# A third buffer for a batch's keys, loaded three batches ahead, in the attention of a fused four-layer kernel

## The chip, the cores and the metric

The kernel runs on one core of a Trainium2 chip. Its engines are TensorE (PE), VectorE (DVE), ScalarE (ACT), GpSimd (POOL) and SyncE (SP), which here only issues transfers. The metric is device time in microseconds. Before the change three runs gave 1250.69, 1258.85 and 1259.64 us, a median of 1258.85.

## The reference

Tokens `x` [32, 32, 512] in f32 go through four residual layers: `x = x + layer(x)`.

- Layers 0 to 2: a matrix picked by a batch's condition, a dense layer with a picked low-rank adapter, and a picked 512 x 512 matrix.
- Layer 3: grouped-query attention with a paged cache.

```python
q = einsum('bsd,ed->bse', x, Wq)        # 32 query heads of 128
k = einsum('bsd,ed->bse', x, Wk)        # 8 key heads
v = einsum('bsd,ed->bse', x, Wv)
q, k = rope(rmsnorm(q)), rope(rmsnorm(k))
kc = k_cache[block_table]               # 16 pages of 32 keys a batch
vc = v_cache[block_table]
scores = where(valid, q @ [kc, k] * SCALE, -1e30)
o = softmax(scores) @ [vc, v]
x = x + o @ Wo
```

There are 32 batches of 32 tokens. A batch has 512 cached and 32 new keys for each of 8 key heads, and each key head serves 4 query heads.

## The kernel before, in words

The program has two parts. `stage_layers` computes layers 0 to 2. `stage_project_attend_output` computes layer 3: the projections (8 key heads x 8 tiles of tokens, the results stored to scratch tensors `q_d`, `k_d`, `v_d` in HBM), the attention, and the output product with `Wo`. Every engine has its own written order of instructions, and they meet only at semaphores.

The attention works in units. A unit is one key head of one batch: its 4 query heads x 32 tokens are the 128 rows. There are 32 x 8 = 256 units; four units are a group, whose output is copied from PSUM to `ost` by one ACT instruction (L1577). For unit n:

- ACT rounds the keys, `k_hi` (L1487), seven units ahead of PE (`EARLY`); POOL computes `k_lo`, the rest (L1052).
- DVE splits the queries of a group the same way, `q_hi` (L1259) and `q_lo` (L1265), two groups ahead: the queries of batch b + 1 are first touched when PE begins batch b.
- PE computes scores in three passes four units ahead (`AHEAD`). DVE adds the mask and takes the extreme (L1240), ACT takes the exponential (L1464), PE transposes, DVE copies (`keep`, L1292), PE multiplies by the values (L1111, and L1116 for the new ones).

Keys, queries and values of a batch have two buffers each: `kT`, `q` and `vc` with `vd`, chosen by the batch's number modulo 2. PE, DVE, POOL and ACT each run a loop whose body is two batches (`UNROLL` = 16 units), and ACT also issues six of a batch's 16 value pages.

SP issues everything else. Its function `batches` has, for batch b, in this order: one register load of the 16 page numbers of batch b + 2 (`pages_of`, L576); waits until the queries and keys of batch b are split; the queries (L583), the new keys (L584) and 16 key pages (L590) of batch b + 2; a wait until batch b is multiplied (`valued`); the new values (L837) and ten value pages (L598) of batch b + 2; a wait for the group's output, and its store (L922). L925 is its loop. An instruction that computes an address is named ISA or REGISTER_ALU in the order of instructions, and FUSED_REGOPS, ALU_OP or MOVE in the trace.

The work tiles of the projections (`sq`, `ta`, `tb`, `qn`, `qst`, `vst`, 40192 bytes a partition at `at_work`) lie idle during the attention until the output product takes that room over.

## Time and profile before

| | us |
|---|---|
| three runs | 1250.69, 1258.85, 1259.64 |
| median | 1258.85 |
| the profiled execution's own time | 1246.46 |
| its span | 1244.4 |
| granted TensorE clock, mean | 0.986 |

One execution was taken by the hardware profiler; all rows below are from it. The span runs from the first to the last instruction, and the execution's time is 2.1 us longer. The stages follow one another: layers 0 to 2 until about 110 us, projections until about 440, attention until about 1050, output product until the end. A start time is counted from the start of the span. Busy time of PE includes modelled ends. "A <- B" in a table of waits says that A's engine stood idle until B ended.

### The profile page before, as it was taken

What the parts mean: (1) busy time and instruction counts of PE and PEld (TensorE: products, weight loads), DVE (VectorE), ACT (ScalarE), POOL (GpSimd) and SP (SyncE); (2) the same over time, 40 slices, a digit from 0 to 9 for tenths busy, and PEclk for the clock granted to TensorE, in tenths of its full rate; (3) what the DMA queues carried; (4) which work ended last, traced back from release to release, by engine and by line L of the source; (5) the groups of instructions that cost most, each with busy time, mean ns of one, the idle gap of its engine ahead of it and who ended that gap; (6) DMA issues with size and microseconds to landing.
All of it is one profiled execution on the core that took longest, in us unless ns stands there. A gap on an engine that the chain in (4) does not pass through costs nothing.

```text
span 1244.4 us, 28172 instructions
## 1 busy us (share of the span) xinstructions
PE 1184.6 (95%) x8010; PEld 1039.6 (84%) x8010; DVE 825.2 (66%) x1748; ACT 680.1 (55%) x1581; POOL 725.5 (58%) x567
## 2 busy tenths in 40 slices
PE   7986899999999999999999999999999997799998
PEld 5633788888888889899999999999999986588887
DVE  7575667778676877777877777777777776422221
ACT  4164344444443477677777777777777775421121
POOL 1200889999999965555555555555555563144443
PEclk9998899999999999999999999999999999799999
DMA  9265744344535589999999999999999996777774
GB/s 349 102 205 168 220 128 108 108 138 127 139 87 146 153 225 284 284 291 301 278 290 291 278 296 291 283 310 281 298 296 267 290 314 233 239 207 223 207 226 121
DMA packets 253871, 282.59 MB, mean 227 GB/s; under 512 B 56037, under 2 KB 208613, under 8 KB 253830
## 3 DMA queue, kind: packets, MB, share of 16 engines
q1 hardware_dynamic: 244758, 257.44, 70.4%
q10 hardware_dynamic: 9072, 24.65, 6.9%
q8 instruction: 20, 0.33, 0.1%
q14 instruction: 21, 0.17, 0.0%
HBM read 235.74 MB, written 46.27 MB: 227 GB/s over the span
## 4 chain that ended last, share of the span: by engine, by line
POOL 34%; issue 22%; PE 13%; SPq 13%; DMA 6%; DVE 2%; ACT 1%; POOLq 1%; ACTq 0%; DVEq 0%
POOL att_k_lo L1052 16%; SPq L590 6%; POOL prj_rstd L1040 6%; POOL prj_qn L1044 5%; PE pa_pair L107 4%; PE pa_pair L108 4%; PE pa_pair L109 4%; POOL prj_ta L1034 4%; SPq L598 3%; POOL prj_rs L1038 2%; DMA all_wo<-in_wo_t 2%; SPq L576 2%; DMA all_room_a<-inv_scratch 1%; DMA inv_scratch<-att_invT 1%; DVE out_wo_lo L1379 1%
## 5 line engine op out<-in xcount | busy, mean ns | idle before, releaser
L1240 DVE CUSTOM_DVE_ANT_1 att_neg<-att_mask,pa_pair 128x576 f32<-128x576 f32 x256 | 192.8, 754 | 119.7 <-PE pa_pair L109 116.8
L1464 ACT ACTIVATE att_prob<-att_neg,att_nmax 128x544 f32<-128x544 f32 x256 | 191.4, 748 | 112.2 <-DVE att_nmax L1240 106.0
L1052 POOL TENSOR_TENSOR att_k_lo<-att_kT,att_k_hi 128x544 fp32r<-128x544 f32 x128 | 174.4, 1363 | 125.8 <-ACT att_k_hi L1487 125.8
L1052 POOL TENSOR_TENSOR att_k_lo<-all_room_a,att_k_hi 128x544 fp32r<-128x544 f32 x124 | 168.0, 1357 | 128.2 <-ACT att_k_hi L1487 128.2
L1292 DVE COPY att_pT<-pa_pt 128x512 f32<-128x512 f32 x256 | 175.9, 687 | 31.8 <-PE pa_pt L1092 31.8
L107 PE MATMUL pa_pair<-prj_wt_hi,early_xT_lo 128*128 128x512 f32 (+1 forms) x512 | 180.3, 352 | 8.8 <-DVE prj_wt_lo L1302 8.8
L108 PE MATMUL pa_pair<-prj_wt_lo,early_xT_hi 128*128 128x512 f32 (+1 forms) x512 | 174.7, 341 | 0.0
L109 PE MATMUL pa_pair<-prj_wt_hi,early_xT_hi 128*128 128x512 f32 (+1 forms) x512 | 173.1, 338 | 0.0
L107 PE MATMUL pa_pair<-att_k_hi,att_q_lo 128*128 128x288 f32 (+1 forms) x512 | 168.5, 329 | 1.1 <-POOL att_k_lo L1052 1.1
L1092 PE MATMUL pa_pt<-all_ident,att_prob 128*128 128x128 f32 x1024 | 153.6, 272 | 4.7 <-ACT att_prob L1464 4.6
L1092 PEld LDWEIGHTS pa_pt<-all_ident,att_prob 128*128 128x128 f32 x1024 | 120.9, 140 | 38.5 <-issue 22.7
L1066 POOL TENSOR_TENSOR all_room_a<-all_room_a 128x1024 f32<-128x1024 f32 x32 | 78.2, 2445 | 121.7 <-DMA all_room_a<-inv_scratch 121.7
L109 PE MATMUL pa_pair<-att_k_hi,att_q_hi 128*128 128x288 f32 (+1 forms) x512 | 147.3, 288 | 0.0
L108 PE MATMUL pa_pair<-att_k_lo,att_q_hi 128*128 128x288 f32 (+1 forms) x512 | 147.3, 288 | 0.0
L1111 PE MATMUL pa_pair<-att_pT,att_vc 128*128 128x128 f32 x1024 | 136.8, 277 | 1.6 <-DVE att_pT L1292 0.9
L1111 PE MATMUL pa_pair<-att_pT,all_room_b 128*128 128x128 f32 x1024 | 135.6, 275 | 1.8 <-ACT prj_qst L1528 0.9
L1498 ACT ACTIVATE prj_sq<-pa_pair 128x512 f32<-128x512 f32 x64 | 38.3, 599 | 174.1 <-PE pa_pair L109 174.1
L1111 PEld LDWEIGHTS pa_pair<-att_pT,att_vc 128*128 128x128 f32 x1024 | 125.6, 193 | 2.5 <-DVE att_pT L1292 1.1
L1111 PEld LDWEIGHTS pa_pair<-att_pT,all_room_b 128*128 128x128 f32 x1024 | 124.4, 192 | 2.7 <-issue 2.1
L1395 DVE TENSOR_TENSOR out_o_lo<-all_room_a,out_o_hi 128x1024 fp32r<-128x1024 f32 x32 | 40.2, 1257 | 116.8 <-ACT out_o_hi L1548 116.8
L107 PEld LDWEIGHTS pa_pair<-prj_wt_hi,early_xT_lo 128*128 128x128 f32 x512 | 98.0, 191 | 20.8 <-DVE prj_wt_lo L1302 9.0
L1034 POOL TENSOR_TENSOR prj_ta<-prj_ta,prj_tb 128x640 f32<-128x640 f32 x64 | 101.3, 1583 | 21.3 <-DVE prj_tb L1342 21.2
(146 smaller groups left out, 2629.8 us busy)
## 6 DMA issues: line engine op xcount, KB each, us to landing
all_room_a<-in_k_cache_t SPq DMA_DIRECT2D x256, 128.0 KB, 3.5
att_kT<-in_k_cache_t SPq DMA_DIRECT2D x256, 128.0 KB, 3.6
all_room_b<-in_L_cond_v_cache SPq DMA_DIRECT2D x166, 128.0 KB, 3.6
att_vc<-in_L_cond_v_cache SPq DMA_DIRECT2D x160, 128.0 KB, 3.8
q_scratch<-prj_qst SPq DMA_DIRECT2D x64, 256.0 KB
o_scratch<-att_ost SPq DMA_DIRECT2D x32, 512.0 KB, 5.6
all_room_a<-o_scratch SPq DMA_DIRECT2D x32, 512.0 KB, 3.6
all_room_a<-inv_scratch SPq DMA_DIRECT2D x32, 512.0 KB, 5.4
```

The costliest lines, as they stand in the source:

```text
L107: pe.matmul(out, w_lo, x_hi, start=first, stop=False)
L108: pe.matmul(out, w_hi, x_lo, start=False, stop=False)
L109: return pe.matmul(out, w_hi, x_hi, start=False, stop=last)
L590: eng.dma_start(tile[:, j].rearrange("p h t -> p (h t)"), k_pages[bass.ds(page, 1)].rearrange("a d x -> (a d) x")).then_inc(sem, 16)
L1034: g.tensor_tensor(ta[s][:], ta[s][:], tb[s][:], ALU.add).then_inc(pool_step, 1)
L1052: g.tensor_tensor(k_lo[j % SPLITS][:], kT[j // HK % 2][:, :, j % HK, :], f32(k_hi[j % SPLITS][:]), ALU.subtract).then_inc(k_split, 1)
L1066: g.tensor_tensor(o_n[s], o_n[s], inv_rows[s], ALU.mult).then_inc(o_scaled, 1)
L1092: t = pe.transpose(bank[:, c * P:(c + 1) * P], p[:, c * P:(c + 1) * P], ident[:])
L1111: pe.matmul(o, vc[s][:, c, cols], pT[j % 2][:, c, :], start=(c == 0 and j % GROUP == 0), stop=False)
L1240: v.tensor_tensor_reduce(halves[0], halves[1], ps[j % 2][:, :, 0:KA], 1.0, 3.0e38, ALU.add, ALU.min, nmax[j % 2][:]).then_inc(maxed, 1)
L1292: v.tensor_copy(pT[j % 2][:], pt[bank_of(j)][:].rearrange("p (c q) -> p c q", c=NCH)).then_inc(kept, 1)
L1464: act.activation(prob[j // GROUP % 2][:, j % GROUP, :], neg[j % 2][:, 0:KEYS], ACT.Exp, bias=nmax[j % 2][:, 0:1], scale=-1.0, accum_out=to ...
```

## The change

Four things:

- A third key buffer `kT2` is placed at `at_work`, in the projections' work room. Keys go to buffer b modulo 3, with three semaphores `k_in`; queries and values keep two buffers.
- SP loads the keys of batch 2 before its loop. In the loop, batch b issues queries and values of batch b + 2 and keys of batch b + 3. So queries and new keys are issued by two functions, and the page numbers are read in two register loads: ten numbers for the values of b + 2, then 16 for the keys of b + 3.
- All attention loops have bodies of six batches, since six is a multiple of 2 and 3: five turns on PE, DVE, ACT and POOL, and the last two batches written out as before. SP's loop makes four turns, and its last six batches are written out.
- Semaphore values are computed from `round_of`.

```diff
-def load_new_keys(eng, q_d, k_d, b, q, tile, q_sem, sem):
-    eng.dma_start(q[:], q_d[bass.ds(b, 1)]...).then_inc(q_sem, 16)
+def load_queries(eng, q_d, b, tile, sem):
+    eng.dma_start(tile[:], q_d[bass.ds(b, 1)]...).then_inc(sem, 16)
+
+def load_new_key(eng, k_d, b, tile, sem):
     eng.dma_start(tile[:, NPP]..., k_d[bass.ds(b, 1)]...).then_inc(sem, 16)
...
-    UNROLL = 2 * HK
+    BATCHES = 6
+    UNROLL, TAIL = BATCHES * HK, 2 * HK
+    LOOPS = (B * HK - TAIL) // UNROLL
+    K_SLOTS = 3
...
-        kT = [kT0, free.sb("kT1", [P, PG, HK, PS])]
+        kT = [kT0, free.sb("kT1", [P, PG, HK, PS]), Region(nc, "att", at_work, WORK).sb("kT2", [P, PG, HK, PS])]
...
+        def round_of(it, batch, slots):
+            return it * (BATCHES // slots) + batch // slots + 1
...
+                pages2 = pages_of(nc, table, 2, 0, NPP, mybir.EngineType.SP)
+                load_keys(sp, 2, 2, pages2)
+
                 def batches(it, tail):
-                    for slot in range(2):
-                        b = it * 2 + slot
-                        if not tail:
-                            pages = pages_of(nc, table, b + 2, 0, NPP, mybir.EngineType.SP)
-                            sp.wait_ge(q_split, (b + 1) * HK)
+                    for batch in range(BATCHES):
+                        b, slot = it * BATCHES + batch, batch % 2
+                        pages = pages_of(nc, table, b + 2, 0, NPP - ACT_PAGES, mybir.EngineType.SP)
+                        sp.wait_ge(q_split, (b + 1) * HK)
+                        load_queries(sp, q_d, b + 2, q[slot], q_in[slot])
+                        if not (tail and batch == BATCHES - 1):
+                            key_pages = pages_of(nc, table, b + K_SLOTS, 0, NPP, mybir.EngineType.SP)
                             sp.wait_ge(k_split, (b + 1) * HK)
-                            load_keys(sp, b + 2, slot, pages)
-                            sp.wait_ge(valued, (b + 1) * HK)
-                            load_values(sp, b + 2, slot, pages)
+                            load_keys(sp, b + K_SLOTS, batch % K_SLOTS, key_pages)
+                        sp.wait_ge(valued, (b + 1) * HK)
+                        load_values(sp, b + 2, slot, pages)
                         sp.wait_ge(o_staged, (b + 1) * (HK // GROUP) + 2)
...
-                with sp.Fori(0, B // 2 - 1) as it:
+                with sp.Fori(0, LOOPS - 1) as it:
                     batches(it, False)
+                batches(LOOPS - 1, True)
...
-                with pe.Fori(0, B // 2 - 1) as it:
+                with pe.Fori(0, LOOPS) as it:
                     for j in range(UNROLL):
                         unit(it, j, False)
-                for j in range(UNROLL):
-                    unit(B // 2 - 1, j, True)
+                for j in range(TAIL):
+                    unit(LOOPS, j, True)
...
                     if j % HK == 0:
-                        act.wait_ge(k_in[j // HK % 2], (it + j // UNROLL + 1) * 16 * PG)
-                    act.activation(k_hi[j % SPLITS][:], kT[j // HK % 2][:, :, j % HK, :], ACT.Copy).then_inc(k_hi_done, 1)
+                        act.wait_ge(k_in[j // HK % K_SLOTS], round_of(it, j // HK, K_SLOTS) * 16 * PG)
+                    act.activation(k_hi[j % SPLITS][:], kT[j // HK % K_SLOTS][:, :, j % HK, :], ACT.Copy).then_inc(k_hi_done, 1)
```

The order of instructions on SP, first place: from the store of a batch's output to the first key page of the next batch in the loop. Before:

```order
L922 ISA [waits pa_o_staged]
L922 DMA o_scratch<-att_ost_2487 128x1024
L576 ISA
L576 TENSOR_LOAD all_table
L916 REGISTER_ALU
L583 ISA [waits pa_k_split,pa_q_split]
L583 DMA att_q_2455<-q_scratch 128x1024
L584 ISA
L584 DMA att_kT_2454<-k_scratch 128x256
```

And now, where L938 is the store, L583 the queries and L588 the new keys:

```order
L938 ISA [waits pa_o_staged]
L938 DMA o_scratch<-att_ost_2488 128x1024
L576 TENSOR_LOAD all_table
L929 REGISTER_ALU
L583 ISA [waits pa_q_split]
L583 DMA att_q_2456<-q_scratch 128x1024
L576 ISA
L576 TENSOR_LOAD all_table
L588 ISA [waits pa_k_split]
L588 DMA att_kT_2454<-k_scratch 128x256
```

A second register load with its address instruction stands between the queries and the keys.

Second place, also on SP: the new values and value pages of the loop's first batch. Before:

```order
L837 DMA att_vd_2478<-v_scratch 128x2x128 [waits pa_valued]
L598 DMA all_room_b<-in_L_cond_v_cache 32x1024 x10
L921 ISA
```

And now (L848 and L602 are the same lines of code):

```order
L848 ISA [waits pa_valued]
L848 DMA att_vd_2479<-v_scratch 128x2x128
L602 ISA
L602 DMA all_room_b<-in_L_cond_v_cache 32x1024
L602 ISA
L602 DMA all_room_b<-in_L_cond_v_cache 32x1024
L602 ISA
L602 DMA all_room_b<-in_L_cond_v_cache 32x1024
```

Each of the ten value pages now has an address instruction of its own, as each key page has before and after.

## Rows read from the trace of the kernel before

**Rows 1.** The page: busy time in us, share of the span and instructions of each engine.

```profile
PE 1184.6 (95%) x8010; PEld 1039.6 (84%) x8010; DVE 825.2 (66%) x1748; ACT 680.1 (55%) x1581; POOL 725.5 (58%) x567
```

**Rows 2.** SP's waits from 445 to 1015: who, for whom, total us, times, longest.

```profile
SPq L837 <- PE pa_pair L1116: 2.0, 2, 1.7
```

**Rows 3.** The chain of waits from 902 to 924, shares of the window by line.

```profile
by line: SPq L590 35.1%; SPq L598 21.2%; SPq L576 18.5%; issue 17.1%; SPq L583 3.8%; SPq L584 3.6%; SPq L922 2.0%; SPq L837 1.9%; SPq L916 0.4%; SPq L921 0.2%; SPq L917 0.2%
```

**Rows 4.** Timeline of SP's transfers: start, us, line, operation, tiles, count.

```profile
446.10 9.69 SPq L590 DMA_DIRECT2D all_room_a<-in_k_cache_t  x16
457.54 0.39 SPq L837 DMA_DIRECT2D att_vd<-v_scratch  x1
...
707.56 4.60 SPq L598 DMA_DIRECT2D att_vc<-in_L_cond_v_cache  x10
...
809.01 0.35 SPq L583 DMA_DIRECT2D att_q<-q_scratch  x1
810.06 8.36 SPq L590 DMA_DIRECT2D att_kT<-in_k_cache_t  x16
818.51 0.38 SPq L837 DMA_DIRECT2D att_vd<-v_scratch  x1
...
998.90 0.35 SPq L583 DMA_DIRECT2D att_q<-q_scratch  x1
1009.00 0.38 SPq L837 DMA_DIRECT2D att_vd<-v_scratch  x1
```

**Rows 5.** ACT's output copies from 448 to 496 and from 1028: ns, first and last start.

```profile
L1577 ACT ACTIVATE att_ost<-pa_pair x6: 597/598/598, 448.3 to 494.8; 128x512 f32<-128x512 f32 x6
L1577 ACT ACTIVATE att_ost<-pa_pair x3: 597/598/601, 1028.3 to 1050.3; 128x512 f32<-128x512 f32 x3
```

**Rows 6.** ACT's waits in the whole span: total us, times, longest.

```profile
ACT att_k_hi L1487 <- DMA all_room_a<-in_k_cache_t: 16.3, 12, 2.5
ACT att_k_hi L1487 <- DMA att_kT<-in_k_cache_t: 6.8, 8, 1.4
```

**Rows 7.** Register loads: SP's in the loop, before it, ACT's under a query transfer.

```profile
L576 SPq TENSOR_LOAD <-all_table x29: 972/2147/2631, 463.6 to 997.6; - x29
L576 SPq TENSOR_LOAD <-all_table x1: 1176/1176/1176, 443.1 to 443.1; - x1
L576 ACTq TENSOR_LOAD <-all_table x2: 283/285/287, 467.1 to 470.0; - x2
```

**Rows 8.** Lines 590, 598 and 925 on SP: ns min/median/max, first and last start.

```profile
L590 SPq DMA_DIRECT2D att_kT<-in_k_cache_t x240: 332/333/1013, 467.5 to 1008.2; - x120
L598 SPq DMA_DIRECT2D att_vc<-in_L_cond_v_cache x150: 365/371/810, 477.7 to 1014.1; - x150
L925 SPq ALU_OP  x14: 41/41/43, 483.3 to 978.8; - x14
L925 SPq FUSED_REGOPS  x14: 78/78/83, 483.7 to 979.2; - x14
```

**Rows 9.** Landing: queries (all, then the last one), and by issue from 445 to 1015.

```profile
DMA to landing us min/median/max: 3.9/5.1/7.3
DMA to landing us min/median/max: 7.3/7.3/7.3
all_room_a<-in_k_cache_t SPq DMA_DIRECT2D x240, 128.0 KB, 3.6
```

**Rows 10.** Timeline of DVE where it first splits the queries of batch 31.

```profile
1010.05 0.42 DVE L1259 CAST att_q_hi<-att_q 128x512 fp32r<-128x512 f32 x1
1011.86 0.76 DVE L1240 CUSTOM_DVE_ANT_1 att_neg<-att_mask,pa_pair 128x576 f32<-128x576 f32 x1 [1.40 <-PE pa_pair L109]
```

**Rows 11.** Windows (busy us, PE clock, DMA share, GB/s), and DMA queues from 490 to 1010.

```profile
700.00:720.00 20.00, 19.52 (x158) 18.29 (x157) 14.93 (x34) 14.78 (x37) 11.53 (x9) 1.00 0.99 290
...
q1 hardware_dynamic: 95971, 129.13, 85.7%
q10 hardware_dynamic: 7834, 21.40, 14.5%
```

More of the change, by code:

```diff
@@ L747, in stage_project_attend_output @@
         lens_ready = m.sem("lens_ready")
-        k_in = [m.sem(f"k_in{i}") for i in range(2)]
+        k_in = [m.sem(f"k_in{i}") for i in range(K_SLOTS)]
         q_in = [m.sem(f"q_in{i}") for i in range(2)]
@@ L1057, in _ @@
                     split(j, j)
-                with pool.Fori(1, B // 2) as it:
+                with pool.Fori(1, LOOPS) as it:
                     for j in range(UNROLL):
                         split(j, it * UNROLL + j)
+                for j in range(TAIL):
+                    split(j, LOOPS * UNROLL + j)
                 def output(it, i):
@@ L1172, in unit @@
                     n = it * UNROLL + j
-                    b = it * 2 + j // HK
+                    slot, uses = j // HK % 2, round_of(it, j // HK, 2)
                     group = it * (UNROLL // GROUP) + j // GROUP
-                    late = tail and j + 2 >= UNROLL
+                    late = tail and j + 2 >= TAIL
                     if j % GROUP == 0:
@@ L1179, in unit @@
                     if j % HK == 0:
-                        pe.wait_ge(v_in[j // HK], (it + 1) * (PG - ACT_PAGES) * 16)
-                        pe.wait_ge(v_act_in[j // HK], (it + 1) * ACT_PAGES * 16)
+                        pe.wait_ge(v_in[slot], uses * (PG - ACT_PAGES) * 16)
+                        pe.wait_ge(v_act_in[slot], uses * ACT_PAGES * 16)
                     values(j, n)
-                    if not (tail and j + AHEAD >= UNROLL):
+                    if not (tail and j + AHEAD >= TAIL):
                         pe.wait_ge(maxed, n + 3)
@@ L1403, in unit @@
                     group = it * (UNROLL // GROUP) + g
-                    if not (tail and j + 3 >= UNROLL):
-                        minimum(j + 3, n + 3, it * 2 + (j + 3) // HK)
-                    if not (tail and j + 1 >= UNROLL):
+                    if not (tail and j + 3 >= TAIL):
+                        minimum(j + 3, n + 3, it * BATCHES + (j + 3) // HK)
+                    if not (tail and j + 1 >= TAIL):
                         keep(j + 1, n + 1)
-                    if not (tail and g >= UNROLL // GROUP):
+                    if not (tail and g >= TAIL // GROUP):
                         if j % GROUP == 0:
@@ L1423, in unit @@
                         dve.wait_ge(maxed, n + 4)
-                        make_mask(it * 2 + 2 + j // HK, j // HK)
-                with dve.Fori(0, B // 2 - 1) as it:
+                        make_mask(it * BATCHES + 2 + j // HK, j // HK % 2)
+                with dve.Fori(0, LOOPS) as it:
                     for j in range(UNROLL):
                         unit(it, j, False)
-                for j in range(UNROLL):
-                    unit(B // 2 - 1, j, True)
+                for j in range(TAIL):
+                    unit(LOOPS, j, True)
                 for c in range(FIRST_GROUPS, 3 * FIRST_GROUPS):
@@ L1556, in unit @@
                         keep_new(j, group)
-                    if not (tail and j + 3 >= UNROLL):
-                        exps(j + 3, n + 3, it * 2 + (j + 3) // HK, group + (j % GROUP + 3) // GROUP)
-                    if not (tail and j + EARLY >= UNROLL):
+                    if not (tail and j + 3 >= TAIL):
+                        exps(j + 3, n + 3, it * BATCHES + (j + 3) // HK, group + (j % GROUP + 3) // GROUP)
+                    if not (tail and j + EARLY >= TAIL):
                         split_k(j + EARLY, n + EARLY, it)
@@ L1562, in unit @@
                     if i < ACT_PAGES and not (tail and ahead >= 2):
-                        page, = pages_of(nc, table, it * 2 + ahead, NPP - ACT_PAGES + i, 1, mybir.EngineType.Activation)
+                        page, = pages_of(nc, table, it * BATCHES + ahead, NPP - ACT_PAGES + i, 1, mybir.EngineType.Activation)
                         load_value_page(act, inp, vc[ahead % 2], NPP - ACT_PAGES + i, page, v_act_in[ahead % 2])
@@ L1575, in unit @@
                         if g % 2 == 0:
[L1576 to L1577 removed]
+                            act.wait_ge(o_stored[j // HK % 2], round_of(it, j // HK, 2) * 16)
+                        act.activation(ost[j // HK % 2][:, g % 2 * GROUP:(g % 2 + 1) * GROUP, :],
                                        po[g % 2][:].rearrange("p (h q) -> p h q", h=GROUP), ACT.Copy).then_inc(o_staged, 1)
[L1580 removed]
+                with act.Fori(0, LOOPS) as it:
                     for j in range(UNROLL):
                         unit(it, j, False)
[L1583 to L1584 removed]
+                for j in range(TAIL):
+                    unit(LOOPS, j, True)
                 for c in range(FIRST_GROUPS, 3 * FIRST_GROUPS):
```

21 lines of the change are left out of this document (9 added, 12 removed).

## The prediction, made before the changed kernel ran

> **What bounds the kernel now.** The page comes first [rows 1]: PE is busy for 95% of the span. That is no verdict, because the page says its matmul ends are modelled, and SyncE (SP), which only issues transfers, is not in the busy table at all. So I asked next who waits for whom. From 445 to 1015 us SP waited 2.0 us in total, in two waits, although its code waits three times in each of 30 batches [rows 2]. In the window of one late batch the chain of waits runs through SP alone, from its register load over the key pages to the value pages [rows 3]. The timeline of SP's transfers shows why: it issues one after the other, and batch follows batch without a pause [rows 4]. The new values of batch 0 are issued at 457.54 and those of batch 29 at 1009.00, so SP takes 551.46 / 29 = 19.02 us a batch.
>
> The other side is the pace of the units. The first six copies of a group's output are 46.5 us apart in five steps, 9.30 us a group or 18.6 a batch; the 62nd of the 64 starts at 1028.3, so over the whole it is 580.0 / 61 = 9.51 a group, 19.02 a batch [rows 5]. That is SP's pace. The difference is 61 x 0.21 = 12.7 us, and it enters where ACT waits for keys: 20 waits, 23.1 us, the longest 2.5 [rows 6]. I read it so: PE could go at 18.6 us a batch, SP can feed it only every 19.02, and the keys are the tile with the earliest need.
>
> **The change on SP, per batch.** The transfers are the same in number and size, except that the keys come one batch earlier. But SP, which never rests, gets more instructions.
>
> 1. *A second register load.* Before, 16 page numbers served keys and values. Now ten are read for the values (page b + 2) and, behind the queries' transfer, 16 for the keys (page b + 3). A load of 16 takes 0.97 to 2.63 us, median 2.15; outside this loop, with no output store just issued, it took 1.18 [rows 7]. ACT's loads of one number take 0.283 and 0.287 while SP's query transfer is in flight, 0.6 and 3.5 us after its issue at 466.45 [rows 7]; so I take the query transfer as harmless and the new load at 1.1, plus 0.1 for the address instruction: +1.2. Bounds 1.07 and 2.25.
> 2. *The first load reads ten numbers instead of 16.* From 0.285 for one and 0.97 for 16, a number costs 0.046, so 0.3 is the least that is saved. If the short load always escaped what makes most loads slow, it would take 0.7 instead of 2.15, about 1.4 less. I take -0.5, nearer to the small end, since the load still stands right behind the output store.
> 3. *Address instructions for the value pages.* Before, a value page reused what its key page had computed. Sixteen key pages with their address instructions take 8.36 us at best, (8.36 - 0.33) / 15 = 0.54 each, of which the transfer instruction is 0.33; ten value pages without take 4.60, (4.60 - 0.37) / 9 = 0.47, of which 0.37 [rows 4, 8]. The rest is 0.20 against 0.10, so +0.10 a page, +1.0 a batch, and +0.1 for the new values.
> 4. *Loop turns.* A turn costs SP 0.4 us (L925's instructions from 483.3 to 483.8, less the 0.1 of the address step that the other batch has) [rows 8]: one in two batches before, one in six now, -0.13.
>
> Sum: 19.02 + 1.2 - 0.5 + 1.0 + 0.1 - 0.13 = **20.7 us a batch**. With the bounds of the two loads it is 19.02 + 1.07 - 1.4 + 1.1 - 0.13 = 19.66 and 19.02 + 2.25 - 0.3 + 1.1 - 0.13 = 21.94.
>
> The Trainium skill, page "Runtime: NRT & Kernel Launch", section "Instruction fetch mechanics", puts a register load at about 200 ns a register, for registers filled from HBM. For this table in SBUF the trace disagrees (16 in 0.97 at best). By that figure the new load would cost 3.3, the first would lose 1.2, the batch would take 22.1 us, and the kernel about 1336 in an estimate from the page.
>
> **From the batch to the end.** SP starts the stage at 443.1 in both. Now the keys of batch 2 come first, with a load of 1.18, their new part and 16 pages (9.7 in the first batch [rows 4]): about 11.5. With the short load, without a store ahead, the queries of batch 2 are issued at 455.6. Those of batch 31 are then issued at 455.6 + 29 x 20.7 = 1055.9 and land 5.1 later (median [rows 9]): 1061.0. Who needs them? DVE splits them at 1010.05, and its idle time behind that is 1.40 [rows 10], so they may land at 1011.45 without cost. Before they landed at 998.9 + 7.3 = 1006.2, with 5 us to spare. So the split, and PE behind it, comes 1061.0 - 1011.45 = **49.5 us later**. The keys are no longer what is late; the queries are next. The values follow the query issue by about 18 us and 4 more to land, with 23 to their use, so they are barely in time; they would cost the same pace, not more.
>
> Even at an unchanged 19.02 a batch, the last queries would land at 455.6 + 551.6 + 5.1 = 1012.3, 1 us too late: the third buffer moves the deadline from the keys to the queries, but cannot make SP's row of issues shorter.
>
> Small terms: ACT's key waits vanish in the last two batches (-1). Loop bodies are three times as long: +3, explained at the third rival. ACT's six value pages, PE, DVE and POOL have the same work; their fewer loop turns lie inside 2 us of new slack a batch. After batch 29 both versions store, fetch the weights and finish alike.
>
> Total: 49.5 - 1 + 3 = +51.5 on the profiled execution's 1246.5, so 1298. The median of the three runs is 12.4 above the profiled execution and the lowest 4.2 above, so I put half of the 12 on top: **1304**.
>
> **Rivals.**
>
> *Transfers set the pace (no change).* The 16 DMA engines are shown busy for 0.99 of this stage [rows 11]. SP's long issues and slow loads would then be push-back of a full queue. A batch put together from the shortest rows [rows 4, 7] takes 9.50 from the queries to the new values (809.01 to 818.51), 4.60 for the value pages and 0.97 for the load; with about 0.5 for the new values, 0.6 for the store and 0.4 for address steps that is 16.6. So up to 2.4 us of 19.02 may be push-back; the 1.7 us of new instructions would eat into it and the bytes would keep 19.0. Time 1247 to 1259. The Trainium skill, page "DMA: Bandwidth & Descriptors", section "Issuing engines are not separate DMA queues", points this way: the sequencer's share of a transfer is usually small beside the transfer itself. Against it in the trace: 0.33 us is by far the commonest issue, and a page lands 3.6 us after its issue at the median [rows 8, 9], where a full queue would hold it longer and longer. Chance 0.08.
>
> *The keys in time (faster).* The same 2.4 us, but as a collision that the new order avoids: 16.6 + 1.07 for the second load - 0.27 for the shorter first one + 1.1 for step 3 - 0.07 for the turns = 18.4, under the 18.6 of the units. Then PE sets the pace, the 12.7 us fall away, 1 us comes back for the late first queries, and the time is 1235 in the profile. It decides at 18.6 us on SP. No row shows a run of batches without long issues. Chance 0.05.
>
> *Code that no longer stays (slower than my sum).* In the attention the trace has no fetch of instructions from 490 to 1010 us: only the two data queues are listed [rows 11]. All loop bodies are now three times as long. A turn may have to fetch its first piece and wait, and SP has three such turns with nothing to hide them. A page takes 3.6 us to land [rows 9], and a fetch is smaller, so up to 3 us a turn, 9 in all; I took +1 each. With 3 us each and the load at its upper bound: 1320 to 1345. The Trainium skill, same page on the runtime, same section, says that a branch to a target outside the window of two pages waits for a fetch; the trace does not show such a branch. Chance 0.15.
>
> The forecast keeps 0.72.
>
> **Range.** Low: 19.66 a batch lands the last queries at 455.6 + 570.1 + 5.1 = 1030.8, +19.4, so 1265 with the -1. High: 21.94 gives 455.6 + 636.3 + 5.1 - 1011.45 = +85.5, with 9 of fetches 1340, and 1345 with part of the distance to the runs. The two rivals without a loss are left out (0.13). A difference of 1% (12.6 us) is about what a measurement of this kernel can tell from none; it is reached from 19.5 us a batch on (29 x 19.5 + 460.7 - 1011.45 = 14.8, less the small terms). Faster by over 1%: 0.04. Within 1%: 0.08. Slower by over 1%: 0.88.
>
> **What would show it.** In the new profile: SP still without waits, 20.7 us from one batch's new values to the next; the load behind the queries near 1.1 and the ten-number load near 1.5; value pages at 0.57 each; no ACT wait for keys; instead DVE idle before the split of the queries (or PE before the values), once a batch, and output copies 10.3 us apart. The forecast is wrong if SP waits for `k_split`, `q_split` or `valued` in most batches, which would mean it has time left, or if the issues shrink with the distance between them.

## The result, and the profile after

The changed kernel takes 1328.2 us at the median of four runs (1327.05 to 1331.97), the kernel before 1256.4 beside it; the ratio is 1.057 [1.052, 1.062]. The forecast was 1304 in a range from 1265 to 1345, slower at 0.88. So the sign held and the size was 24 us short. The profiled execution took 1328.51 us, its span is 1326.4, so 82.0 us more than the profiled execution before.

First, does SP still never wait? The waits of SP's queue from 445 to 1090 us (total us, times, longest), the answer to [rows 2]:

```profile
SPq L848 <- PE pa_pair L1136: 1.1, 4, 0.3
```

It waits 1.1 us in thirty batches, so it still sets the pace, and with nothing to spare. The rows of its new values, key loads and value pages give the pace and the prices (ns min/median/max, first and last start), the answer to [rows 4, 7, 8]:

```profile
L848 SPq DMA_DIRECT2D att_vd<-v_scratch x29: 383/434/1952, 467.5 to 1073.3; - x29
...
L576 SPq TENSOR_LOAD <-all_table x59: 962/987/2018, 454.8 to 1081.0; - x59
...
L602 SPq DMA_DIRECT2D all_room_b<-in_L_cond_v_cache x150: 315/320/1367, 468.4 to 1080.2; - x150
...
L602 SPq DMA_DIRECT2D att_vc<-in_L_cond_v_cache x150: 315/326/1580, 490.0 to 1089.8; - x150
...
L594 SPq DMA_DIRECT2D att_kT<-in_k_cache_t x319: 332/333/1648, 444.9 to 1072.9; - x160
```

From batch 0 to batch 28 the new values are 605.8 us apart: 21.64 a batch, where I had 20.7 and the kernel before 19.02. The minima and medians of the pages are as before, or lower; the maxima are not: 1648 ns for a key page was 1013, 1580 for a value page 810.

The chain of waits in a window of 22 us late in the attention, the answer to [rows 3], is again SP's alone:

```profile
by line: SPq L594 36.2%; SPq L602 19.7%; issue 17.7%; SPq L576 16.3%; SPq L848 3.8%; SPq L588 3.3%; SPq L938 1.8%; SPq L583 1.6%; SPq L941 0.4%; SPq L937 0.2%
```

The timeline of SP's transfers over two batches (start, us, line, tiles, count) shows how uneven the same piece of work is:

```profile
939.80 9.15 SPq L594 DMA_DIRECT2D att_kT<-in_k_cache_t  x16
949.04 0.39 SPq L848 DMA_DIRECT2D att_vd<-v_scratch  x1
949.62 6.76 SPq L602 DMA_DIRECT2D all_room_b<-in_L_cond_v_cache  x10
...
959.25 0.36 SPq L583 DMA_DIRECT2D att_q<-q_scratch  x1
...
970.34 0.80 SPq L848 DMA_DIRECT2D att_vd<-v_scratch  x1
971.32 5.33 SPq L602 DMA_DIRECT2D att_vc<-in_L_cond_v_cache  x10
```

Ten value pages take 6.76 and 5.33 us here; in [rows 4] they took 4.60.

Who waits now? DVE's and PE's rows of the list of waits, the answer to [rows 6]. There is no row of ACT waiting for keys left:

```profile
DVE att_q_hi L1279 <- DMA all_q<-q_scratch: 43.5, 14, 5.1
DVE att_q_hi L1279 <- DMA att_q<-q_scratch: 40.4, 11, 5.9
...
PE pa_pair L1131 <- DMA all_room_b<-in_L_cond_v_cache: 18.0, 10, 3.0
```

The queries are late in 25 batches, by 83.9 us in all, and the value pages in ten more places, by 18.0. The timeline of DVE where it splits the queries of batch 31, the answer to [rows 10]:

```profile
1088.21 0.43 DVE L1279 CAST att_q_hi<-att_q 128x512 fp32r<-128x512 f32 x1 [5.90 <-DMA att_q<-q_scratch]
```

It was 1010.05 before: 78.2 of the 82.0 us are there.

Last, what the queues moved from 490 to 1060 us (packets, MB, share of the 16 engines), the answer to [rows 11]:

```profile
q1 hardware_dynamic: 91579, 124.23, 75.2%
q10 hardware_dynamic: 7585, 20.72, 13.0%
q8 instruction: 39, 0.64, 0.5%
q14 instruction: 68, 0.56, 0.4%
```

The two instruction queues were not in [rows 11] at all. And a turn of SP's loop, here from the chain around 846 us (start, us, what), costs ten times what it did:

```profile
846.22 0.04 SPq L941
846.27 4.10 issue
850.37 0.08 SPq L941
850.45 0.04 issue
850.49 0.96 SPq L576
```

The three turns stand still for 3.50, 5.18 and 4.10 us, the last of them between two instructions of the same line. In each of the three, q14 fetches a piece of 8 KB, and SP goes on 1.3 to 1.7 us after that fetch began; so I take the pause for a wait for code.

The granted TensorE clock has a mean of 0.97 over the attention (445 to 1090 us), where it was 1.00 before (445 to 1010). Since SP waits for PE for 1.1 us in all, I do not put the pace down to it.

**Where SP's 21.64 us go.** From the trace's records of SP between the new values of batch 0 and of batch 28, divided by 28:

| kernel | period | 30 transfer issues | over 0.8 us, of 840 | register loads | turns, standing still | all other |
|---|---|---|---|---|---|---|
| before | 19.07 | 11.75 | 14 | 2.11 | 0 | 5.21 |
| changed | 21.64 | 12.71 | 49 | 2.60 | 0.46 | 5.87 |
| six_but_not_sp | 20.34 | 12.87 | 47 | 2.22 | 0 | 5.25 |
| bodies_of_six | 20.63 | 12.79 | 46 | 1.99 | 0.76 | 5.09 |
| pe_code_of_two | 20.71 | 11.74 | 19 | 2.55 | 0.55 | 5.87 |
| two_buffers_in_new_code | 21.32 | 11.97 | 47 | 2.97 | 0.48 | 5.90 |
| load_twice | 20.24 | 11.56 | 15 | 3.38 | 0 | 5.30 |
| load_twice_own_addresses | 20.37 | 11.03 | 17 | 3.23 | 0 | 6.11 |
| third_buffer_relieved | 20.17 | 11.83 | 31 | 1.94 | 0.54 | 5.87 |

(Before is 19.07 here and 19.02 in [rows 4], which count one batch more. Turns of the short loop, 0.4 us each, are in "all other".) Compared with before, the changed kernel pays 0.49 for loads, 0.46 for turns, 0.66 for other instructions, and 0.96 for transfer issues whose number has not changed. The last is what I had no term for.

### The profile page after: what moved, and what is told of

Same layout as the page of the kernel before. It is cut to its first block, busy times and chain, and to the rows that moved or that the text cites. A ratio compares the mean times of both kernels' runs of the same rounds, so it can differ in the third digit from the quotient of the medians.

```text
span 1326.4 us, 28182 instructions
## 1 busy us (share of the span) xinstructions
PE 1214.0 (92%) x8010; PEld 1059.6 (80%) x8010; DVE 833.0 (63%) x1748; ACT 678.2 (51%) x1581; POOL 729.9 (55%) x567
## 4 chain that ended last, share of the span: by engine, by line
PE 35%; SPq 34%; issue 9%; DMA 8%; DVE 3%; POOL 1%; ACT 1%; DVEq 0%; POOLq 0%; ACTq 0%
SPq L594 14%; SPq L602 10%; PE pa_pair L107 9%; PE pa_pair L108 9%; PE pa_pair L109 9%; SPq L576 5%; PE pa_pair L1131 3%; PE pa_pair L1182 2%; DMA all_room_a<-inv_scratch 2%; DMA all_wo<-in_wo_t 2%; SPq L848 1%; POOL all_room_a L1086 1%; DVE out_o_lo L1415 1%; PE pa_pt L1112 1%; SPq L938 1%
## 5 line engine op out<-in xcount | busy, mean ns | idle before, releaser
L1070 POOL TENSOR_TENSOR att_k_lo<-att_kT,att_k_hi 128x544 fp32r<-128x544 f32 x168 | 230.3, 1371 | 214.6 <-ACT att_k_hi L1507 213.9
L1131 PE MATMUL pa_pair<-att_pT,all_room_b 128*128 128x128 f32 x1024 | 142.7, 284 | 40.8 <-DMA all_room_b<-in_L_cond_v_cache 18.0
L1070 POOL TENSOR_TENSOR att_k_lo<-all_room_a,att_k_hi 128x544 fp32r<-128x544 f32 x84 | 116.2, 1386 | 112.0 <-ACT att_k_hi L1507 111.5
L1131 PEld LDWEIGHTS pa_pair<-att_pT,all_room_b 128*128 128x128 f32 x1024 | 129.6, 198 | 46.4 <-issue 31.6
L1112 PE MATMUL pa_pt<-all_ident,att_prob 128*128 128x128 f32 x1024 | 158.1, 278 | 3.6 <-ACT att_prob L1484 3.6
L1131 PE MATMUL pa_pair<-att_pT,att_vc 128*128 128x128 f32 x1024 | 141.3, 282 | 21.7 <-DVE att_pT L1312 15.7
L1112 PEld LDWEIGHTS pa_pt<-all_ident,att_prob 128*128 128x128 f32 x1024 | 124.4, 144 | 37.5 <-issue 19.4
L1131 PEld LDWEIGHTS pa_pair<-att_pT,att_vc 128*128 128x128 f32 x1024 | 128.5, 197 | 26.6 <-DVE att_pT L1312 19.1
L1415 DVE TENSOR_TENSOR out_o_lo<-all_room_a,out_o_hi 128x1024 fp32r<-128x1024 f32 x32 | 43.9, 1373 | 117.9 <-ACT out_o_hi L1568 117.8
L107 PE MATMUL pa_pair<-out_wo_hi,out_o_lo 128*128 128x512 f32 x256 | 103.9, 406 | 14.9 <-DVE out_wo_lo L1399 7.4
L1052 POOL TENSOR_TENSOR prj_ta<-prj_ta,prj_tb 128x640 f32<-128x640 f32 x64 | 101.1, 1580 | 22.3 <-DVE prj_tb L1362 22.2
```

What stands on the lines that cost most here:

```text
L107: pe.matmul(out, w_lo, x_hi, start=first, stop=False)
L1052: g.tensor_tensor(ta[s][:], ta[s][:], tb[s][:], ALU.add).then_inc(pool_step, 1)
L1070: g.tensor_tensor(k_lo[j % SPLITS][:], kT[j // HK % K_SLOTS][:, :, j % HK, :], f32(k_hi[j % SPLITS][:]), ALU.subtract).then_inc(k_split, 1)
L1112: t = pe.transpose(bank[:, c * P:(c + 1) * P], p[:, c * P:(c + 1) * P], ident[:])
L1131: pe.matmul(o, vc[s][:, c, cols], pT[j % 2][:, c, :], start=(c == 0 and j % GROUP == 0), stop=False)
```

## The experiments

Twelve kernels, each against the kernel before on the same chip. Ratios are of such pairs, with 95% intervals. The code excerpts are shortened: lines between those shown, and lines that only follow from them, are left out.

**One part alone: the second load.** In the kernel before, all 16 numbers of the next batch are read again behind the queries' transfer (and its issue comes ahead of the new keys'); the key pages use the second set, the value pages still share the addresses.

```
 sp.wait_ge(k_split, (b + 1) * HK)
+load_queries(sp, q_d, b + 2, q[slot], q_in[slot])
+key_pages = pages_of(nc, table, b + 2, 0, NPP, mybir.EngineType.SP)
-load_keys(sp, b + 2, slot, pages)
+load_keys(sp, b + 2, slot, key_pages)
+pages = [pages[0], *key_pages[1:]]
```

> The kernel before, with one register load more in a batch: the 16 page numbers are read behind the output's store, as before, and again behind the queries' transfer; nothing else. Theory SP (the row of SP's instructions sets the pace of the attention, 19.07 us a batch, and whatever is added to it comes out at the end): the new load takes 0.98 us as in the trace of the changed kernel, with 0.1 around it, so 29 x 1.08 = 31 us more, ratio 1.025. Rival T (the transfers set the pace, SP's issues only reflect their queue): 0, ratio 1.000.

Measured: 1285.7 us, ratio 1.020 [1.016, 1.025]. SP's line of its new values runs from 457.4 to 1043.3, 29 batches of 20.20 us, +1.18 over before. And the cost goes where the theory puts it, to ACT waiting for keys, 58.8 us where [rows 6] have 23.1:

```profile
ACT att_k_hi L1495 <- DMA all_room_a<-in_k_cache_t: 34.7, 14, 4.6
...
ACT att_k_hi L1495 <- DMA att_kT<-in_k_cache_t: 24.1, 14, 2.8
```

One instruction of about 1.2 us on an engine that by the busy rows does nothing made the kernel 2% slower: SP was the bound, and the transfers (99% busy) were not. The ratio is a little under the expected 1.025, whose rival was 1.000.

**The load moved, not doubled.** As above, but the first load is unused and falls away.

```
+load_queries(sp, q_d, b + 2, q[slot], q_in[slot])
+pages = pages_of(nc, table, b + 2, 0, NPP, mybir.EngineType.SP)
 load_keys(sp, b + 2, slot, pages)
```

> The kernel before, with its one register load a batch moved from behind the output's store to behind the queries' transfer. Theory SP: the load takes 0.98 instead of 2.11 us, SP needs 17.95 us a batch, less than the 18.6 of the units, so SP begins to wait for the splits and the keys come in time: 12.7 us less, ratio 0.990. Rival T: 0, ratio 1.000.

Measured: 1249.1 us, ratio 0.993 [0.988, 0.998]. The load did not become short there:

```profile
L576 SPq TENSOR_LOAD <-all_table x30: 1192/1957/2870, 444.2 to 993.3; - x30
```

So it is not its place behind the queries that spares a load, but, as I read it, the time since the output store (tested below): with the first load gone, the query transfer comes earlier (at 728.81, for a store at 728.07) and the loads behind such query transfers still start within 1.6 us of the store. In the changed kernel the ten-number load takes up that stretch, and the one of 16 comes after it. The ratio came out near the expected 0.990 all the same, but not by the expected way. The period is 18.83 for 19.07, of which 0.09 is in the loads (2.02 for 2.11) and 0.23 in shorter issues (11.52 for 11.75); why the issues are shorter is open.

**The address instructions.** load_twice, and the value pages compute their own addresses too, from the first load.

```
-pages = [pages[0], *key_pages[1:]]
```

> The kernel before, with the second register load and with the value pages addressed from the first load, the key pages from the second, as in the changed kernel (but 16 numbers in both, two key buffers, bodies of two batches). Theory SP with the prediction's step 3 (+1.0 to 1.1 us a batch for the address instructions): 29 x 2.1 = 61 us, ratio 1.049. If an address instruction costs only what it shows by itself (issues of value pages got shorter by 0.05 in the changed kernel, so the pitch grows by 0.04 a page) it is 29 x 1.6 = 46 us, ratio 1.037. Rival T: 0.

Measured: 1293.8 us, ratio 1.028 [1.021, 1.034]; from 458.7 to 1049.8 it is 20.38 a batch, +0.18 over load_twice (+0.13 from batch 0 to 28). The new instructions are there, ten a batch, but the issues of the value pages became shorter. First load_twice, then this kernel:

```profile
L602 SPq DMA_DIRECT2D all_room_b<-in_L_cond_v_cache x150: 331/370/704, 457.9 to 1028.7; - x150
...
L602 SPq DMA_DIRECT2D att_vc<-in_L_cond_v_cache x150: 335/370/968, 479.3 to 1048.1; - x150
```

```profile
L602 SPq DMA_DIRECT2D all_room_b<-in_L_cond_v_cache x150: 315/316/1227, 459.2 to 1034.4; - x150
...
L602 SPq DMA_DIRECT2D att_vc<-in_L_cond_v_cache x150: 315/316/1024, 481.6 to 1055.6; - x150
```

My third step had 1.1 us a batch; it is 0.1 to 0.2. By the table's columns the new instructions cost 0.81 a batch, 0.53 of that comes back in shorter issues (0.37 becomes 0.316 in each of ten value pages, and the mean falls from 0.378 to 0.331), and the register loads happened to be 0.15 shorter too. Both expectations, 1.049 and 1.037, were too high for the interval, and against load_twice the ratio alone shows no clear difference.

**Bodies of six alone.** The kernel before with all its attention's loops over six batches and two buffers of keys.

```
+BATCHES = 6
+UNROLL, TAIL = BATCHES * HK, 2 * HK
+K_SLOTS = 2
```

> The kernel before, with attention loops of six batches on all engines; two key buffers, one register load, the same order of transfers. It tells what longer code costs by itself. Theory C1 (only the turns of SP's loop cost, some 4.3 us each as in the trace of the changed kernel, less 0.4 for the turns that go): 4 x 4.3 - 15 x 0.4 = 11 us, ratio 1.009. Theory C2 (code that runs on outside its loop window also lengthens single issues, by the 1.0 us a batch that is open between my sum and the trace): 11 + 29 = 40 us, ratio 1.032. Rival: 0 or a gain from fewer turns.

Measured: 1300.3 us, ratio 1.030 [1.024, 1.035]. The longer code by itself, with one load and shared addresses, costs 20.63 - 19.07 = 1.56 us a batch: 0.76 in turns of SP's loop (5.04, 4.92, 5.47 and 5.80 us) and 1.04 in longer issues, less 0.24 in the other columns of the table. That is theory C2 of the expectation (1.032) and not C1 (1.009).

**The changed kernel with two buffers.** All of the new code, but keys two batches ahead.

```
-K_SLOTS = 3
+K_SLOTS = 2
-load_keys(sp, 2, 2, pages2)
-if not (tail and batch == BATCHES - 1):
```

> The changed kernel with two key buffers in place of three: the keys of batch b + 2 are issued in batch b, nothing is issued ahead of the loop, everything else (two register loads, addresses, bodies of six) as changed. It tells what the third buffer is worth by itself. Theory Q (the prediction: the third buffer only moves the tightest need from the keys to the queries, since SP issues as much as before): the difference to the changed kernel is within a few us, so ratio 1.055 to 1.06 to the kernel before. Rival K (keys asked for earlier do help, and the loss is all in the other parts): this kernel is slower than the changed one by 10 us or more, ratio over 1.065.

Measured: 1317.5 us, ratio 1.050 [1.040, 1.060], profiled 1315.05 against 1328.51 with the third buffer. So the third buffer takes nothing off, and in the profiles it adds 13 us. ACT's waits for keys are back (58.4 us), in place of DVE's for queries (83.9). New values of batch 0 are issued at 458.6 for 467.5, since batch 2's keys no longer come first. The expectation had the two kernels within a few us of each other; the rival, that two buffers would be slower, fell. In the table the issues are 0.74 a batch shorter than in the changed kernel and the loads 0.37 longer. The shorter issues are those of the value pages, a mean of 0.334 us for 0.438, while the key pages are longer (0.437 for 0.414). I have no cause for any of this, and the intervals of the two ratios overlap a little.

**Whose code lengthens the issues?** First guess: SP's own fetches. SP's part written out over 30 batches, the other engines as before:

```
-with sp.Fori(0, B // 2 - 1) as it:
+for it in range(B // 2 - 1):
```

> The kernel before, with SP's 15 turns of two batches written out as 30 batches of straight code; all other engines as before. Theory O (SP's long issues come from the fetch of SP's own code, where it does not stay): no turns (15 x 0.4 = 6 us less), but about 1.0 us a batch of longer issues: 29 - 6 = 23 us more, ratio 1.018. Rival E (the fetches of the other engines' code, or the distance of the transfers, lengthen SP's issues): 6 us less, ratio 0.995.

Measured: 1257.2 us, ratio 0.999 [0.994, 1.004]. Its code is now fetched throughout, 8 KB a piece (from 490 to 1010 us; then SP's waits from 445 to 1020), and SP even waits for PE:

```profile
q14 instruction: 16, 0.13, 0.1%
```

```profile
SPq L837 <- PE pa_pair L1116: 37.3, 26, 2.7
```

The guess fell: SP's own straight code costs nothing, and gives 1.3 us of room a batch. Only 2 of its 840 issues are over 0.8 us. The rival had 0.995, theory O 1.018.

The other engines' long bodies, SP's loop left at two:

```
-with sp.Fori(0, LOOPS) as it:      (of bodies_of_six)
+with sp.Fori(0, B // 2 - 1) as it:
```

> The kernel before, with bodies of six batches on PE, DVE, ACT and POOL, and SP's loop left at two batches. Theory O: SP keeps 19.07 us a batch and its short issues; PE loses 4 to 5 us at each of five turns, of which 0.47 us a batch (2.8 us in six) is made up because PE is faster than SP: about 5 x 2 = 10 us more at most, ratio 1.000 to 1.008. Rival E: 29 us or more, ratio 1.023.

Measured: 1294.6 us, ratio 1.030 [1.019, 1.041]. The queues' rows from 490 to 1010 us:

```profile
q8 instruction: 38, 0.62, 0.5%
q14 instruction: 43, 0.35, 0.2%
```

47 of SP's 840 issues are over 0.8 us, where before had 14. They stand where q8 fetches a piece of 16 KB: of 41 such fetches between batches 0 and 28, 37 have one starting 0.2 us before to 0.6 us behind them, and issues that start in the microsecond behind a fetch take 1.19 us in the mean. One example, around a fetch at 774.9 us. SP's key pages then (ns min/median/max), the median without a fetch being 333:

```profile
L594 SPq DMA_DIRECT2D all_room_a<-in_k_cache_t x4: 333/525/1572, 774.4 to 777.3; - x4
```

and what all queues moved from 774.8 to 775.2 us; the issue of 1.57 us starts at 775.02:

```profile
q1 hardware_dynamic: 16, 0.07, 54.5%
q8 instruction: 1, 0.02, 20.6%
```

In the changed kernel it is 29 of 42 fetches. Behind the small fetches of q14 the mean issue is 0.55 us here, where that of all issues is 0.43. Forty fetches of 0.8 us are 33 us, 1.1 a batch, about what the issues grew by (12.87 for 11.75). The ratio is the rival's (1.023 or more), not theory O's (at most 1.008).

**TensorE's code short again, in the changed kernel.** If q8 carries TensorE's code, this removes it.

```
-with pe.Fori(0, LOOPS) as it:
-    for j in range(UNROLL):
+with pe.Fori(0, B // 2 - 1) as it:
+    for j in range(TAIL):
         unit(it, j, False)
```

> The changed kernel (three buffers of keys, all its other loops over six batches), but TensorE's loop again over two batches, fifteen turns and the rest, as before the change. Theory F: what lengthens SyncE's issues is the fetching of TensorE's code, 16 KB at a time; six_but_not_sp had 41 of those in the attention, and an issue that met one took 1.2 us for 0.4, so about 1.1 us a batch. With TensorE's body short they are not there: the ten-odd issues over 0.8 us in each ten batches go, the changed kernel's 21.64 us a batch becomes 20.5 (the second load, the address instructions and three long turns of SyncE's loop remain), and the time 1328 becomes 1290 to 1300, ratio 1.032. Rival G: the code of every engine counts alike, and TensorE's is a third of it: 21.3 us a batch, 1316 to 1320. Rival H: it is the third buffer's extra transfers, not fetches: unchanged, 1325 to 1330.

Measured: 1312.6 us, ratio 1.044 [1.034, 1.055], profiled 1303.7 against 1328.5. From 490 to 1010 us q8 is gone and q14 is not:

```profile
q1 hardware_dynamic: 87373, 118.17, 79.2%
q10 hardware_dynamic: 7179, 19.60, 13.9%
q14 instruction: 65, 0.53, 0.3%
```

The issues are back at 11.74 us a batch (before: 11.75), those over 0.8 us down from 49 to 19. The period is 20.71, where theory F said 20.5 and G 21.3. The times do not decide for F: its 1290 to 1300 us and ratio of 1.032 are missed, the median lies between F's times and G's 1316 to 1320, and the profiled execution was the fastest of four (the others took 1311 to 1316). F stands by the trace, where the fetches, the long issues and 0.93 of the expected 1.1 us a batch are gone together.

The Trainium skill, page "Runtime: NRT & Kernel Launch", section "Instruction fetch mechanics", says that TensorE has 128 KB for instructions, refilled in blocks of 16 KB. The row above for the changed kernel is 0.64 MB in 26.3 batches (570 / 21.64), 24 KB a batch and 146 KB in six: over that size, while two batches' 49 KB are under it. The trace agrees with both figures as far as it goes. By the same section a fetch is mostly hidden; for TensorE that may be so, but SP's issues pay for it here.

**The output store ahead of the value pages.** In the kernel before. The next load then comes over 5 us behind the store, not right behind it.

```
 sp.wait_ge(valued, (b + 1) * HK)
-load_values(sp, b + 2, slot, pages)
 sp.wait_ge(o_staged, (b + 1) * (HK // GROUP) + 2)
 sp.dma_start(o_d[...], ost[slot]...)
+load_values(sp, b + 2, slot, pages)
```

> The kernel before, with the store of a batch's output issued ahead of its value pages instead of behind them, so that some 5 us lie between the store and the register load. In the run with the moved load the load stayed at 2.0 us although it stood behind the queries' transfer; ACT's short loads were slow only 0.7 to 2.4 us after a store. Theory W (a register load is slow while the output's store reads SBUF): the load takes 0.98 us, SP needs 17.9 us a batch, PE sets the pace at 18.6: 12 us less, ratio 0.990. Rival: the load is slow for another reason and keeps 2 us: ratio 1.000.

Measured: 1250.5 us, ratio 0.992 [0.986, 0.997], profiled 1243.8 against 1246.5. The load is 0.97 us in every batch, and SP now waits, 37.0 us, for work that it used to come late for:

```profile
L576 SPq TENSOR_LOAD <-all_table x30: 969/974/1177, 444.7 to 989.9; - x30
```

```profile
SPq L920 <- PE pa_pair L1117: 20.3, 29, 1.6
SPq L921 <- ACT att_ost L1578: 16.7, 29, 0.6
```

The store slows something else instead: the first value page, now right behind it, takes 0.90 us in the mean, where the first of the ten took 0.44 before. So of the 1.13 us that the load gives back 0.46 are lost again. The period is 18.71 a batch: the pace of the units, 18.6 in [rows 5]. With load_moved (0.993) it is the best of the fourteen kernels, and it has two buffers.

**Can it be better still?** The same, and ScalarE issues eight of a batch's 16 value pages instead of six.

```
-ACT_PAGES = 6
+ACT_PAGES = 8
```

> The kernel before with the output store issued ahead of the value pages, and ACT_PAGES 8 for 6, so that SyncE issues eight pages of values a batch and ScalarE eight. The theory (SyncE's row of instructions set the pace before, at 19.0 us a batch, and the units do at 18.7 once its slow register load is gone): SyncE had 1.3 us a batch to spare with the store ahead, and gets 0.8 more to spare, which is worth nothing. SyncE waits over 55 us, the period stays 18.7, ratio 0.990 to 0.995. Rival: SyncE still sets the pace behind those waits, so its 0.8 us a batch comes off: ratio 0.973. Rival against: ScalarE, which gets two loads and two issues more (1 us a batch), was itself at its limit: 19.3 us a batch, ratio 1.01.

Measured: 1328.1 us, ratio 1.053 [1.038, 1.068]. All three expectations failed. PE's waits from 490 to 1010 us say the greater part of why:

```profile
PE pa_pair L1112 <- DMA all_room_b<-in_L_cond_v_cache: 33.2, 12, 4.7
PE pa_pair L1112 <- DMA att_vc<-in_L_cond_v_cache: 8.0, 8, 2.3
```

ScalarE issues one page in each of its units; the eighth goes out in the last unit before the batch that needs it. A unit is 2.3 us (18.6 / 8) and a page of ScalarE's lands 4.4 us after its issue at the median, so PE waits at nearly every new batch. That it is this eighth page I read from the order and did not test. The two rows are 41 us, and the period, 21.17 for 18.71, is 60 us over this stretch (24.6 batches). The granted clock is 0.96 in it, where it was 1.00 with the store ahead alone; that could be the rest, an estimate of 4% of 520 us. SP's saving was real (it now waits 114.0 us for PE) and worthless.

**The third buffer with its bad company removed.** The changed kernel, TensorE and VectorE at bodies of two, the store ahead of the value pages.

```
-with dve.Fori(0, LOOPS) as it:      (pe likewise, as in pe_code_of_two)
+with dve.Fori(0, B // 2 - 1) as it:
-load_values(sp, b + 2, slot, pages)
 sp.wait_ge(o_staged, (b + 1) * (HK // GROUP) + 2)
 sp.dma_start(o_d[...], ost[slot]...)
+load_values(sp, b + 2, slot, pages)
```

> The changed kernel, its third buffer kept, with TensorE's and VectorE's loops again over two batches, and the output store issued ahead of the value pages. SyncE's work by the sums so far: 17.4 us a batch with the store ahead in the two-buffer kernel, + 1.17 for the second load, + 0.13 for the address instructions, + 0.25 for its five long turns: 18.9 to 19.1 us a batch against 18.7 of the units, and some 8 us for batch 2's keys ahead of the loop. Theory: 1255 to 1268, ratio 1.004; so 60 us of the changed kernel's time lay in code and order and not in the buffers. Rival: with SyncE off the limit the third buffer hides what the units still wait for, and it comes out below 1245 (ratio under 0.992). Rival: the fetches of ScalarE's and GpSimd's code (8 KB pieces) hurt as much as TensorE's: 1290 or more.

Measured: 1294.1 us, ratio 1.030 [1.019, 1.040], profiled 1290.9, period 20.17. Half right: 38 us of the 82 are gone, the loads are 0.97 each, and fetches of q8 are gone. But I had 19.0 a batch, and the time is the one that the last rival named (1290 or more). Its reason, ScalarE's and GpSimd's fetches, does not show: in pe_code_of_two, with q14's fetches left, an issue in the microsecond behind one takes 0.43 us in the mean, and none of 70 such fetches has an issue over 0.8 us starting 0.2 us before to 0.6 us behind it.

SP's register loads of this kernel, those of ten numbers and of 16 together, also answer my second step:

```profile
L576 SPq TENSOR_LOAD <-all_table x59: 947/975/989, 454.6 to 1040.4; - x59
```

Between batches 0 and 28 those of ten take 0.959 us in the mean and those of 16 take 0.979. Away from a store, reading ten numbers instead of 16 saves 0.02 us and not 0.3. (Eight numbers, in the last kernel below, take 0.53.)

Turns took 0.54 instead of 0.25 (4.26, 5.98 and 4.74 us), and the issues 11.83 a batch; I had built the sum on a kernel in which SP had room and its key pages a mean of 0.349 us, where here, without room, it is 0.378, as it was before the change (0.382). The first value page, again right behind the store, takes 0.79, and all value pages 0.400, where load_twice_own_addresses has 0.331. That a row of issues without a pause lengthens them is a reading I did not test.

With ScalarE's eight pages on top:

```
-ACT_PAGES = 6
+ACT_PAGES = 8
```

> The same as third_buffer_relieved, with ACT_PAGES 8 for 6. SyncE then has 18.1 to 18.3 us of work a batch against 18.7 of the units, so here the third buffer stands without SyncE at its limit. Theory: the keys of two buffers came in time already in the kernel with the store ahead, so the third brings nothing: within 0.5% of store_ahead_and_act_eight, ratio 0.990 to 0.997. Rival: the third buffer takes the last waits for keys away and gains another 1%: ratio 0.982. Rival: the 8 us of batch 2's keys ahead of the loop still stand on the path: 1.000 to 1.005.

Measured: 1316.6 us, ratio 1.047 [1.037, 1.057], where theory and rivals had 0.982 to 1.005. As in its pair with two buffers PE waits for value pages (38.1 us from 490 to 1010), so it does not tell what a third buffer is worth where SP has room. That stays open; but ACT's list of waits in the kernel with the store ahead, from 445 to 1060 us, has no row for keys any more, so there is little left that it could take away.

## Why the prediction was right, and where it was short

- **What bounds the kernel: right.** SP without waits, before and after; load_twice, load_moved and store_ahead_of_values moved the time with SP's row of instructions, up and down.
- **The keys no longer late, the queries next: right.** The last queries were to be issued at 1055.9 and were at 1082.9. The first ones were put at 455.6 and came at 456.08, so nearly all of the 27 us is in the period: 29 x 0.91 by these two times. Of the other signs, the output copies are 10.8 us apart (forecast 10.3).
- **Term 1, the second load, +1.2: right.** load_twice measured 1.17. In the changed kernel a load behind the queries takes 0.98 (forecast near 1.1).
- **Term 2, the shorter first load, -0.5: right in size, wrong in its reason.** Both loads together cost 0.49 more than the one before, where terms 1 and 2, without the address instruction, had 0.6 (1.1 - 0.5); the mean of the ten-number load is 1.62, forecast near 1.5. But the 0.3 that I called the least saving, at 0.046 a number, does not exist: an undisturbed load takes 0.96 for ten numbers and 0.98 for 16 (third_buffer_relieved). The 0.49 came off the part that the store adds, and how much is open: the same short load takes 1.84 in two_buffers_in_new_code and 1.50 in pe_code_of_two. That -0.5 fits is luck.
- **Term 3, the address instructions, +1.1: too high.** It is 0.13 to 0.18 alone, or 0.28 if the loads are left out of the comparison. I subtracted two rows that stood 100 us apart and took the issue of a page for a constant; where a value page's address is new, the issue itself is shorter. In the changed kernel the value pages do follow each other at 0.63 us (forecast 0.57, before 0.50), but by long issues, so that this sign came near is chance.
- **Term 4, the turns, -0.13 and 1 us each: too low.** Each of SP's three is 3.5 to 5.2 us, above the bound of 3 us that I took from a page's landing. That is +0.46 a batch.
- **The term that was missing: longer issues, +0.96 a batch net.** I had written that a longer body costs its own engine a stall at the turn. I didn't ask what TensorE's fetches do to SP. Value pages alone should have made the issues 0.5 us shorter (third term), so nearer 1.5 is to be explained. TensorE's fetches are 0.97 of it, by pe_code_of_two. The rest stands in the value pages, 0.390 us in the mean there and 0.331 in load_twice_own_addresses; its cause is open.
- **The sum, from the experiments.** 19.07 + 0.98 (second load) - 0.49 (the first, 1.62 for 2.11) + 0.13 (addresses) + 1.56 (bodies of six) = 21.25. The same code with two buffers measures 21.32; with the third it is 21.64, and the last 0.32 stay open. The terms are from different kernels, so the near agreement is partly chance: with load_twice's net 1.17 for the second load the sum is 21.44. The forecast was 24 us off and not more because term 3 was too high by 0.9 us a batch, where the missing term and the turns together were 1.4 and more. On the profiled execution it was 30 us off (1298 for 1328.5): the 6 us that I put on top for the distance to the runs were not there, and happened to help.
- **The figure of 22.1 us a batch** beside my sum is nearer to 21.64 than mine, by chance: it has 3.3 us for a load that took 0.98. The time of 1336 beside it leaves out the small terms and the 6 us, so it does not compare with 1304.
- **The rivals.** "Transfers set the pace" fell with load_twice: one more register load, no transfer more, and 2.0% longer. "The keys in time" fell: the keys were in time, and something else was late. "Code that no longer stays" was true as well: the result lies in its span of 1320 to 1345. That the time fits its span is luck in part, since the span has the second load at its upper bound of 2.25. I gave it 0.15, with stalls of up to 3 us a turn on SP and no effect of one engine's fetches on another. bodies_of_six says what it is worth by itself: 3.0% of the 5.7%, more than half of the loss.
- **"Even at an unchanged pace the third buffer gains nothing": right.** Two buffers in the same new code are at 1317.5.

## What to carry to other kernels

An engine that only issues transfers is missing from the busy rows, and can be the bound: look whether it ever waits, and price every register load and address step on it. A deeper buffer moves the deadline of one tile to the next; it cannot help an issuer that has no time left. If it needs a longer loop body, the price can be paid in fetched code, here for TensorE's body above all, and on an engine other than the one that fetches. Behind a load that is slow only sometimes, look at what was issued a microsecond or two before it: here one store issued 5 us earlier took 0.8% off (ratio 0.992, at most 0.997).

## What the runs showed of the hardware that I had not expected

- A fetch of 16 KB for TensorE's code and a transfer issue on SP at the same moment: the issue takes 1.0 to 1.2 us in the mean (four kernels) instead of 0.33 to 0.4. Fetches of 8 KB on q14 show hardly any of this (0.43 in pe_code_of_two), and SP running straight through 30 batches of code none.
- A turn of a loop whose body no longer stays: SP stood still for 3.5 to 6.0 us. ScalarE's four turns in the changed kernel took 2.7 to 3.5. VectorE's, also with a body of six batches, stayed at 0.17.
- A register load of 16 numbers takes 0.97 to 0.99 us, every time, when it starts over 5 us behind the issue of a 512 KB store out of SBUF (29 loads in store_ahead_of_values), and up to 2.9 when it starts within 1.6 us of it (load_twice, load_moved). It does not grow evenly with the numbers: 0.28 us for one (ScalarE, [rows 7]), 0.53 for eight, 0.96 for ten, 0.97 for 16.
- A value page's issue takes 0.316 us at the median when an address instruction of its own stands ahead of it, and 0.370 when it reuses an address. A key page's, always with its own, takes 0.333.
